# Scores of the second attention of the last image as fp32 products on four row groups

### Which function is being tuned?

```python
def _L0_ffn_ref(x, Wg, bg, Wqkv, bqkv, Wproj, bproj, A, ba, Bm, bb):
    ...
    xf = x.reshape(t, d)
    probs = jax.nn.softmax(xf @ Wg.T + bg, axis=-1)
    top_w, top_idx = jax.lax.top_k(probs, TOPK)
    combine = jnp.zeros((t, NUM_EXPERTS), x.dtype).at[jnp.arange(t)[:, None], top_idx].add(top_w)
    h = jnp.einsum('td,erd->ter', xf, A) + ba
    hw = h * combine[:, :, None]
    delta = jnp.einsum('ter,eor->to', hw, Bm) + combine @ bb
    delta = delta * SCALING
    qkv = xf @ Wqkv.T + bqkv + delta
    ...
    attn = jax.nn.softmax(jnp.einsum('bhsd,bhtd->bhst', q, k) * SCALE, axis=-1)
    out = jnp.einsum('bhst,bhtd->bhsd', attn, v)
    out = jnp.transpose(out, (0, 2, 1, 3)).reshape(b, s, d)
    return out @ Wproj.T + bproj
...
h = _L0_tok_ref(x, L0_tok_channel_weights)
h = jnp.concatenate([jnp.broadcast_to(cls_tok, (h.shape[0], 1, h.shape[2])), h], axis=1)
h = h + _L0_attn_ref(_layernorm(h, axis=-1), ...)
h = h + _L0_ffn_ref(_layernorm(h, axis=-1), ...)
```

### What was edited?

For the last image (the eighth of each core) the pieces, their stores and reads and the steps mx2, max2, mt2, shift2, st2 and probs2 are gone. In their place k_moved shuffles the keys within each group of 32 partitions, q_rows and k_rows copy queries and keys with a mask by row (and with ones in three key rows), and mxr_0 to mxr_2 and str_0 to str_2 multiply them in fp32, four heads at a time on four row groups of 32, eight products into four banks. The maxima are transposed by mtr and subtracted from three query rows on VectorE (q_shifted). To put a head's queries and keys into one group of 32 rows, the columns of the projection weights are ordered by head for all images, and the stack interleaves queries and keys. The starts in PLAN and the banks in SLOTS are new for all images and steps, and the pooled tokens have five buffers where there were six. The diff is cut: of PLAN and SLOTS a few lines are shown.

```diff
-    "mt2": (14125, 15524, 20623, 22816, 25713, 28028, 29734, 31326),
+    "mt2": (14003, 14850, 20875, 21529, 25581, 27590, 29239, None),
-    "mt2": (16, 17, 17, 10, 10, 17, 17, 17),
+    "mt2": (14, 10, 17, 16, 10, 10, 10, 10),
-    "st2_0": (14444, 15732, 21302, 24266, 26425, 28188, 30076, 31485),
+    "st2_0": (14472, 15964, 21251, 23379, 26384, 28108, 29856, None),
-    "av2": (14948, 17121, 22088, 24463, 26740, 29221, 30646, 32122),
+    "av2": (14910, 16882, 22055, 23877, 26823, 28917, 30157, 31389),
-    "v2": (9915, 15534, 17478, 22618, 25125, 27331, 29471, 30932),
+    "v2": (9607, 15149, 17350, 22434, 24993, 27073, 29249, 30396),
-    "v2": (17, 10, 17, 17, 17, 10, 14, 17),
+    "v2": (17, 12, 10, 17, 17, 17, 11, 16),
-    "qk2": (9610, 12226, 16607, 18695, 21696, 24678, 27026, 28567),
+    "qk2": (9829, 12249, 16302, 18447, 21750, 24312, 26482, 28541),
-    "out2": (16255, 18171, 23510, 25517, 27832, 31130, 31870, 32944),
+    "out2": (16000, 18012, 22972, 25385, 27868, 30912, 31604, 32246),
-    "out2": (10, 16, 12, 12, 10, 16, 12, 17),
+    "out2": (17, 16, 12, 12, 17, 10, 17, 17),
+    "mxr_0": (None, None, None, None, None, None, None, 29989),
+    "mxr_1": (None, None, None, None, None, None, None, 29517),
+    "mxr_2": (None, None, None, None, None, None, None, 29139),
+    "mtr": (None, None, None, None, None, None, None, 30372),
+    "str_0": (None, None, None, None, None, None, None, 30694),
+    "str_1": (None, None, None, None, None, None, None, 31108),
+    "str_2": (None, None, None, None, None, None, None, 30594),
...
+    "mxr_0": (10, 10, 10, 10, 10, 10, 10, 40),
+    "mxr_1": (10, 10, 10, 10, 10, 10, 10, 44),
+    "mxr_2": (10, 10, 10, 10, 10, 10, 10, 44),
+    "str_0": (10, 10, 10, 10, 10, 10, 10, 44),
+    "str_1": (10, 10, 10, 10, 10, 10, 10, 41),
+    "str_2": (10, 10, 10, 10, 10, 10, 10, 40),
...
-H1_DEPTH, PT_DEPTH = 4, 6
+H1_DEPTH, PT_DEPTH = 4, 5
...
+        q_rows = sb("q_rows", [128, MB, T])
+        k_rows = sb("k_rows", [128, MB, T])
+        row_max = sb("row_max", [128, 2, HG, RG])
+        row_kind = sb("row_kind", [128, 1 + MB])
...
             if third < 2:
-                return w[rows, 0:2 * D].rearrange("p (m s d) -> p s m d", m=MB, s=2)[:, third]
-            return w[rows, 2 * D:3 * D].rearrange("p (m d) -> p m d", m=MB)
+                return w[rows, 0:2 * D].rearrange("p (h s d) -> p s h d", h=H, s=2)[:, third]
+            return w[rows, 2 * D:3 * D].rearrange("p (h d) -> p h d", h=H)
...
-                        j0, j1 = QH * sides[0], QH * (sides[-1] + 1)
-                        sp.dma_start(stack[i % 2][DH * b:DH * b + DH, j0:j1].rearrange("d j m t -> d j (m t)"),
-                                     kept[piece, DH * j0:DH * j1].rearrange("(j d) x -> d j x", d=DH)).then_inc(signal, 16)
+                        picked = slice(None) if len(sides) == 2 else slice(sides[0], None, 2)
+                        sp.dma_start(stack[i % 2][DH * b:DH * b + DH, picked].rearrange("d j m t -> d j (m t)"),
+                                     kept[piece].rearrange("(j d) x -> d j x", d=DH)[:, picked]).then_inc(signal, 16)
...
+                elif step in ("mxr_0", "mxr_1", "mxr_2"):
+                    claim(i, step, after=("q_rows", "k_rows"))
+                    groups = {"mxr_0": ((0, T0, 0), (0, T0, 1)), "mxr_1": ((T0, T, 0), (T0, T, 1)), "mxr_2": ((0, T0, 2), (T0, T, 2))}[step]
+                    for x, (q0, q1, t) in enumerate(groups):
+                        for j in range(HG):
+                            rows = slice(RG * j, RG * j + RG)
+                            ins = pe.matmul(by_group(step, i, q1 - q0)[:, j, SL * x:SL * x + T], q_rows[rows, t, q0:q1], k_rows[rows, t, :],
+                                            start=True, stop=True)
+                    ins.then_inc(pe_done, 1)
+                elif step == "mtr":
+                    claim(i, "mtr", after=("maxr_0", "maxr_1", "maxr_2"))
+                    for t, (a, b) in enumerate(((0, T0), (T0, T))):
+                        ins = pe.transpose(place("mtr", i)[:, a:b], row_max[0:b - a, t].rearrange("p j c -> p (j c)"), ident[0:b - a, 0:b - a])
+                    ins.then_inc(pe_done, 1)
+                elif step in ("str_0", "str_1", "str_2"):
+                    claim(i, step, after=("q_shifted",))
+                    groups = {"str_0": ((0, T0, 0), (0, T0, 1)), "str_1": ((T0, T, 0), (T0, T, 1)), "str_2": ((0, T0, 2), (T0, T, 2))}[step]
+                    for x, (k0, k1, t) in enumerate(groups):
+                        for j in range(HG):
+                            rows = slice(RG * j, RG * j + RG)
+                            ins = pe.matmul(by_group(step, i, k1 - k0)[:, j, SL * x:SL * x + T], k_rows[rows, t, k0:k1], q_rows[rows, t, :],
+                                            start=True, stop=True)
+                    ins.then_inc(pe_done, 1)
...
+                elif step == "q_rows":
+                    act.wait_ge(pe_done, max(at(i, "qk2"), last_at(i, *SCORES[2])))
+                    act.wait_ge(dve_done, max(at(0, "kinds"), at(i, "k_moved")))
+                    act.activation(q_rows[:], tiles("qk2", i)[:, 0:MB, 0:T], ACT.Copy, scale=row_kind[:, 0:1]).then_inc(act_done, 1)
+                elif step == "k_rows":
+                    act.wait_ge(dve_done, at(i, "k_moved"))
+                    act.wait_ge(pe_done, last_at(i, *SCORES[2]))
+                    for t in range(MB):
+                        ins = act.activation(k_rows[:, t, :], rest[:, t, :], ACT.Identity, scale=row_kind[:, 0:1], bias=row_kind[:, 1 + t:2 + t])
+                    ins.then_inc(act_done, 1)
+                elif step == "probsr_0":
+                    act.wait_ge(pe_done, max(at(i, "str_0"), last_at(i, "av2")))
+                    if i == 0:
+                        act.wait_ge(pe_done, at(0, "turn_p", "turn_b"))
+                    act.activation(p0[1][:, 0:2 * HG, :].rearrange("p (t j) q -> p j t q", j=HG),
+                                   by_group("str_0", i).rearrange("p j (t q) -> p j t q", t=2)[:, :, :, 0:T],
+                                   ACT.Exp, scale=SC2).then_inc(act_done, 1)
+                elif step == "probsr_1":
+                    act.wait_ge(pe_done, max(at(i, "str_1"), last_at(i, "av2")))
+                    if i == 0:
+                        act.wait_ge(dve_done, at(0, "tails"))
+                    act.activation(p1[1][0:T1, 0:2 * HG, :].rearrange("p (t j) q -> p j t q", j=HG),
+                                   by_group("str_1", i, T1).rearrange("p j (t q) -> p j t q", t=2)[:, :, :, 0:T],
+                                   ACT.Exp, scale=SC2).then_inc(act_done, 1)
+                elif step == "probsr_2":
+                    act.wait_ge(pe_done, max(at(i, "str_2"), last_at(i, "av2")))
+                    if i == 0:
+                        act.wait_ge(dve_done, at(0, "tails"))
+                        act.wait_ge(pe_done, at(0, "turn_p", "turn_b"))
+                    act.activation(p0[1][:, 2 * HG:H, :], by_group("str_2", i)[:, :, 0:T], ACT.Exp, scale=SC2)
+                    act.activation(p1[1][0:T1, 2 * HG:H, :], by_group("str_2", i, T1)[:, :, SL:SL + T], ACT.Exp, scale=SC2).then_inc(act_done, 1)
...
+                elif step == "kinds":
+                    dve.wait_ge(const_ready, 1)
+                    by_row = ident[:].rearrange("p (g r) -> p r g", g=HG)
+                    dve.tensor_reduce(row_kind[:, 0:1], by_row[:, 0:DH, :], AX.XY, ALU.add)
+                    dve.tensor_reduce(row_kind[:, 1:1 + MB], by_row[:, DH:DH + MB, :], AX.X, ALU.add).then_inc(dve_done, 1)
...
+                elif step == "k_moved":
+                    dve.wait_ge(pe_done, at(i, "qk2"))
+                    dve.wait_ge(act_done, last_at(i, "k_rows", "middle2"))
+                    dve.wait_ge(pool_done, last_at(i, "low2"))
+                    dve.stream_shuffle(rest[:], tiles("qk2", i)[:, 0:MB, 0:T], [DH + r % DH for r in range(RG)]).then_inc(dve_done, 1)
+                elif step == "maxr_0":
+                    dve.wait_ge(pe_done, max(at(i, "mxr_0"), last_at(i, "mtr")))
+                    dve.tensor_reduce(row_max[:, 0, :, DH:DH + 2], by_group("mxr_0", i).rearrange("p j (t k) -> p j t k", t=2)[:, :, :, 0:T],
+                                      AX.X, ALU.max).then_inc(dve_done, 1)
+                elif step == "maxr_1":
+                    dve.wait_ge(pe_done, max(at(i, "mxr_1"), last_at(i, "mtr")))
+                    dve.tensor_reduce(row_max[0:T1, 1, :, DH:DH + 2], by_group("mxr_1", i, T1).rearrange("p j (t k) -> p j t k", t=2)[:, :, :, 0:T],
+                                      AX.X, ALU.max).then_inc(dve_done, 1)
+                elif step == "maxr_2":
+                    dve.wait_ge(pe_done, max(at(i, "mxr_2"), last_at(i, "mtr")))
+                    dve.tensor_reduce(row_max[:, 0, :, DH + 2], by_group("mxr_2", i)[:, :, 0:T], AX.X, ALU.max)
```

(178 more changed lines are left out.)

61 lines of the change are left out of this document (8 added, 53 removed), and 227 rows, old and new, of tables (PLAN, SLOTS, STEPS).

### What does the profiler show before the change?

How to read it: one execution, slowest core, us unless ns; L and a number is a source line. 1 busy time by engine, 2 the same in 40 slices (tenths; PEclk the granted TensorE clock), 3 DMA queues, 4 the chain that set the end, 5 groups by cost and what they waited for, 6 DMA issues and landing times.

```text
span 341.0 us, 7675 instructions; the slowest of 8 cores (336.9 to 341.0 us)
## 1 busy us (share of the span) xinstructions
PE 285.1 (84%) x2960; PEld 221.0 (65%) x2960; DVE 222.0 (65%) x441; ACT 178.2 (52%) x292; POOL 96.4 (28%) x141
## 2 busy tenths in 40 slices
PE   2649897898799999979899999799999797778744
PEld 0227654675568767667787876677878686656634
DVE  5443675779597659588835769758865685475531
ACT  7396104302153355485757444958657946655840
POOL 6611467787577601401001030110101001010000
PEclk9999995858599999999999999999999999999995
DMA  5989776845842700700017135007004408270000
GB/s 148 259 161 305 213 229 195 235 131 167 227 128 88 123 20 20 125 20 2 2 37 126 37 71 94 2 19 138 26 2 81 99 12 134 54 134 11 18 20 18
DMA packets 18168, 33.50 MB, mean 98 GB/s; under 512 B 2751, under 2 KB 15252, under 8 KB 18132
## 3 DMA queue, kind: packets, MB, share of 16 engines
q1 hardware_dynamic: 18132, 33.01, 40.8%
HBM read 28.15 MB, written 4.84 MB: 97 GB/s over the span
## 4 chain that ended last, share of the span: by engine, by line
PE 55%; ACT 15%; issue 9%; POOL 9%; DVE 7%; DMA 3%; SPq 1%; DVEq 0%; POOLq 0%; ACTq 0%
PE banks L1195 6%; PE banks L1120 5%; ACT stack L1206 5%; PE banks L1040 5%; PE banks L894 4%; PE banks L873 4%; PE banks L846 4%; PE banks L858 4%; PE banks L1083 3%; DMA xs<-in_x_dram 3%; PE banks L897 3%; POOL xs L749 3%; PE banks L878 3%; POOL xs L734 2%; PE banks L862 2%
## 5 line engine op out<-in xcount | busy, mean ns | idle before, releaser
L1465 DVE TENSOR_REDUCE part<-xs 112x14 f32<-112x896 f32 (+1 forms) x24 | 31.3, 1312 | 15.1 <-DMA xs<-in_x_dram 8.0
L833 PE MATMUL banks<-stack 128*69 128x197 bf16 (+1 forms) x192 | 23.0, 251 | 10.5 <-ACT stack L1206 6.9
L846 PE MATMUL banks<-stack 96*69 96x197 bf16 (+1 forms) x192 | 23.1, 251 | 5.8 <-DVE mx L1535 1.5
L833 PEld LDWEIGHTS banks<-stack 128*69 128x69 bf16 (+1 forms) x192 | 15.4, 105 | 16.2 <-ACT stack L1206 9.2
L894 PE MATMUL banks<-p,va 128*32 128x197 f32 x384 | 25.1, 344 | 0.3 <-ACT keys L1206 0.3
L858 PE MATMUL banks<-keys,ptn 32*69 32x197 f32 (+1 forms) x384 | 22.7, 359 | 1.9 <-ACT keys L1206 0.6
L739 POOL TENSOR_TENSOR pieces<-rest,pieces 128x591 bf16<-128x591 f32 x8 | 10.5, 1317 | 48.5 <-ACT pieces L1206 48.5
L1040 PE MATMUL banks<-wp,o_t 128*128 128x192 f32 x96 | 19.2, 355 | 5.7 <-issue 5.6
L1206 ACT ACTIVATE taken<-banks 128x591 f32<-128x591 f32 x16 | 10.6, 664 | 24.7 <-PE banks L897 22.1
L846 PEld LDWEIGHTS banks<-stack 96*69 96x69 bf16 (+1 forms) x192 | 15.7, 105 | 11.3 <-DVE mx L1535 1.9
L793 POOL TENSOR_TENSOR o_t<-o_t,low 32x197 f32<-32x197 f32 x8 | 5.5, 683 | 59.3 <-DVE o_t L1572 53.8
(11 more groups left out here) (233 smaller groups left out, 721.2 us busy)
## 6 DMA issues: line engine op xcount, KB each, us to landing
xs<-in_x_dram SPq DMA_DIRECT2D x24, 784.0 KB, 5.9
stack<-kept SPq DMA_DIRECT2D x64, 73.9 KB, 4.0
kept<-pieces SPq DMA_DIRECT2D x24, 147.8 KB, 2.8
stack<-kept SPq DMA_DIRECT2D x16, 147.8 KB, 4.3
out_dram<-y SPq DMA_DIRECT2D x8, 96.0 KB
p<-in_L_ffn_Wqkv_dram SPq DMA_DIRECT2D x1, 432.0 KB
out_dram<-y SPq DMA_DIRECT2D x8, 51.8 KB
p<-in_L_attn_w_attn_dram SPq DMA_DIRECT2D x1, 288.0 KB
```

Of the source, the lines that this page charges most:

```text
L833: ins = pe.matmul(place(step, i)[0:k1 - k0, SL * x:SL * x + T], key(i, h, 128)[:, k0:k1], query(i, h, 128)[:, queries:T], start=True, stop ...
L846: ins = pe.matmul(place(step, i)[0:q1 - q0, SL * x:SL * x + T], query(i, h, GR)[:, q0:q1], key(i, h, GR)[:, 0:T], start=True, stop=True)
L1465: return dve.tensor_reduce(part[i % 2][:, t, :], x_buffer(i, t)[:, 0:rows * IMG].rearrange("p (r j w) -> p j r w", r=rows, w=P), AX.XY, AL ...
```

### How fast was the old version?

| what | value |
|---|---|
| median of three runs | 343.24 us |
| the profiled execution | 342.81 us |
| its span on core 2, the slowest | 341.0 us |
| spans of the cores | 336.9 to 341.0 us |
| PE, DVE, ACT, POOL busy | 84%, 65%, 52%, 28% of the span |
| stack<-kept, issue to landing | 4.0 us (median of 64), 4.3 us (of 16) |
| kept<-pieces, issue to landing | 2.8 us (median of 24) |

### What did the forecast say?

It took a chain between TensorE, ScalarE and VectorE to bound the end: 3.2 us saved between the last two value products plus 3 us from the new order, 343.2 - 6.2 = 337.0 us, range 333.0 to 341.0.

### Faster or slower?

The kernel now needs 2.4% less time.

The changed kernel takes 334.38 us (median of 4 runs, 334.30 to 335.28), the kernel before 342.65 us (341.92 to 343.25): a ratio of 0.9755, 95% interval 0.9735 to 0.9774, or 8.3 us less. All medians are of executions in the faster of two states (in the slower one the cores of one die show a lower granted clock), which leaves out one of four in experiment 1, one of ten in experiment 2 and one of five in experiment 4. The page of the changed kernel, of its slowest core (5): the span, the busy time by engine, and TensorE's granted clock in 40 slices.

A forecast was written before the change was run, and what follows sets the result against it.

The forecast's parts named there:

- What bounds the end: Near the end no engine is full; a chain between TensorE, ScalarE and VectorE sets the time.
- The stretch between the last two value products: From the seventh image's value product to the last image's, 14.2 us before: to shrink by 3.2 us.
- three casts that become one subtraction: Last image's casts of the maxima into the stack, 2.5 us of ScalarE, become one VectorE pass: 1.7 us saved.
- maxima out of the way: Last image's maxima no longer stand behind the seventh value product at 311.34: 2 us saved.
- masked copies: Last image's queries and keys: three small activations where there was one cast, costing about 0.5 us.
- The single subtraction: On VectorE behind the seventh value product, of the size of a 0.78 us row.
- The new order: Brings the last two images' projections and scores forward: another 3 us saved, the least certain term.
- TensorE's work: fp32 products on four row groups cost about what the bf16 ones did; TensorE gains nothing.
- Four-bank slots: PSUM slots for the last image's wider products; the new order's 3 us hangs on their being free in time.
- The strongest way to the other side: Wider products stall the seventh image's scores and exponentials by 3 us, new order misses as much: 345 us; slower 0.07.
- The tail: From the last value product at 325.55 to the end of the span: stays at 15.5 us.
- The possible 2 us of a clock that holds: Seventh image's projection fills the hole before the last output projection; clock may give back up to 2 us, none counted.

The follow-up runs named there:

- experiment 1: The changed kernel with the last image's scores again from bf16 pieces, in their former places behind its projection: 349.03 us, ratio 1.0162 to the kernel before.
- experiment 2: The kernel before's order up to the seventh image's maxima, then the new order, with fp32 scores: 341.01 us, ratio 0.9938 to the kernel before.
- experiment 4: The changed kernel with the seventh image's output projection put back ahead of the last value product: 339.32 us, ratio 0.9890 to the kernel before.

### Why was the prediction right, and which term was mis-sized?

It forecast 337.0 us, range 333 to 341, and faster; measured were 334.38 us, a ratio of 0.9755.

The main cause is that the last image's score products and maxima no longer wait for bf16 pieces to go through DRAM, and so run while the seventh image waits for ScalarE's exponentials, together with an order of steps that makes this hole early. The changed kernel starts these products 6.3 us behind the last projection of queries and keys, where the bf16 pieces, in the new order packed by hand once more, were all read back only 15.5 us behind it. The pieces themselves did not hold up the first product to the end, though: before, their traffic had ended by 307.5 us, and the product followed at 308.88 in TensorE's order of steps. Neither part reaches the time alone. With the old order up to the seventh image's maxima and fp32 scores the kernel took 341.01 us (ratio 0.9938 to the kernel before, 2.1 of the 8.3 us). With the new order and bf16 scores it took 349.03 us, and 344.67 us in that second packing, both slower than before; a still better packing was not tried. With everything new, but the maxima behind the seventh value product, it took 344.36 us, 10 us more than the changed kernel. On the slowest core some 3.3 us of this were a lower clock and about 1 us a transposition and a subtraction that the same edit put behind the value projection; the rest were the products and their reductions.

**What bounds the end: right.** It was read as a chain between three engines with holes in each, not as a full engine. TensorE's busy time stayed at 285 us while the span fell from 341.0 to 332.7. In the changed kernel VectorE's last maximum ends at 307.2 us, 1.4 us after the seventh value product began; before, the last of the six ended about 5.4 us after it (316.7 against 311.34).

```profile
315.73 0.96 DVE L1554 TENSOR_REDUCE mx<-banks 128x4 f32<-128x788 f32 x1
```

**The stretch between the last two value products: right, and 0.8 us too large on the slowest core.** Forecast were 3.2 us: 1.7 for three casts that become one subtraction, 2 for maxima out of the way, less 0.5 for masked copies. On the slowest core, and on two others, it fell from 14.2 to 11.8 us, by 2.4; on the five other cores from 15.1 to 11.8, by 3.3. Which part of it is the casts and which the maxima, no run separates. With the old order up to the seventh maxima and fp32 scores it was 11.8 us too, so this term belongs to the new scores and their placement. The masked copies took 2.2 us of ScalarE (1.44 and 0.73) in place of two casts of together 1.4, and lay ahead of the seventh value product; what they cost there no run isolates. The single subtraction took 0.76 us, as forecast.

**The new order: the mis-sized term.** It was put at 3 us and called the least certain. The seventh value product starts 5.6 us sooner (311.34 to 305.78), of which 4.8 lie between the last projection of queries and keys and that product (20.2 to 15.4 us). On the median core the seventh value product starts only 2.4 us sooner (307.4 to 305.0) in the profiled executions, as that projection comes 3.1 us later there. Four of the seventh image's six products for the maxima now stand ahead of that projection, where all six stood behind it. With bf16 scores in the new order the distance was still 16.1 us, so the order makes this lead. What the prediction did not see is that the two terms are not a sum: with bf16 scores the lead of about 4 us was lost again behind the seventh value product, where the stretch to the last value product grew from 14.2 to 22.6 us and more.

**TensorE's work: right.** It called fp32 products on four row groups about as costly as bf16 ones. The first eight of them, 16 matmul records, took 0.95 us; four bf16 products took 0.53 us. The Trainium skill (TensorEngine Tiling (Array Packing), Gotcha 1: PSUM Pressure) says that row tiles working at once need different PSUM banks. That is how the four groups are laid out here, four banks for each step; what it would cost to share a bank no run here shows.

**Four-bank slots: the feared stall did not come.** The strongest way to the other side was that the wide products hold up the seventh image by 3 us, for 345 us. With their products for the maxima moved out of the way the seventh value product came only 0.6 us sooner (14.8 instead of 15.4 us behind the projection).

**The tail: right.** It was forecast to stay at 15.5 us and was 15.2. The possible 2 us of a clock that holds came on one core only, where the last output projection took 2.22 us and the tail 13.5 us. On the slowest core that output projection took 3.73 us, against 4.18 before. The projection of the seventh image was placed in the hole ahead of it, but 3.37 us without work remained ahead of the last one.

**What was missing: the place of the seventh image's projection ahead of the value product.** With it put back there, the changed kernel took 339.32 us, 4.9 us more. Of these, 2.7 are its matmuls and the wait for its heads (the stretch between the value products was 14.5 us on cores at full clock, against 11.8); on the slowest core the rest is a lower clock, in part ahead of the changed step. Before the change it stood there and cost little: it started at 323.38 us, ended at 325.60, and ScalarE's last exponential ended at 325.49, so that it was hidden behind ScalarE.

```profile
323.38 2.22 PE L1040 MATMUL banks<-wp,o_t 128*128 128x192 f32 x12 [0.18 <-ACT p L1384]
...
324.67 0.82 ACT L1401 ACTIVATE p<-banks 128x788 f32<-128x788 f32 x1
```

With the shorter chain it would not be: its heads end at 318.0 us in the changed kernel, the exponentials at 317.5. A shorter chain uncovers work that was hidden, and the new order moves it away.

### What carries over to other kernels?

When an intermediate result goes through DRAM, ask not only whether its wait is on the chain, but which idle stretch of the engine behind it lies inside the round trip: here the wait itself looked harmless (3.09 us of idle VectorE ahead of the last image's first maximum), but in the new order VectorE is idle for 8.2 us when the pieces go through DRAM, and the changed kernel reduces maxima there. Judge a new algorithm and a new order of steps together, since each alone was worth a quarter or less than nothing. And after shortening a chain, look again at all that was hidden behind it.

### What did the runs show of the hardware?

A badly filled hole can be paid twice. The maxima behind the seventh value product made the stretch to the last one 10.6 us longer on the slowest core, and 3.3 us of this were the clock. TensorE, busy for only 2.26 and 2.10 of two stretches of 5 us, each time got a mean granted clock of 0.66 in the next 5 us, and two matmul records of the value projection took 0.86 us instead of 0.49. With bf16 scores in the new order, packed once more, it was busy for 3.30 of 5 us, with no wait on a semaphore longer than 0.8 us in them, and the next 5 us had a granted clock of 0.53. The Trainium skill (TensorE: Matmul & The Clock Gate, HAM oscillation — how this bites in real kernels) describes the same alternation for a kernel whose TensorE waits for DMA between its products; these traces agree in kind, with ScalarE and VectorE as what is waited for. What exactly makes the clock fall was not isolated: with the maxima late, another core of the same execution kept its full clock behind 2.38 of 5 us.
